# Batch 2's scores and first attend moved into batch 3's rank products; the third quarter of the calls reordered

**Profiler page.** How to read it: one execution, slowest core, us unless ns; L and a number is a source line. 1 busy time by engine, 2 the same in 40 slices (tenths; PEclk the granted TensorE clock), 3 DMA queues, 4 the chain that set the end, 5 groups by cost and what they waited for, 6 DMA issues and landing times.

```text
span 247.8 us, 8388 instructions; the slowest of 8 cores (242.7 to 247.8 us)
## 1 busy us (share of the span) xinstructions
PE 216.0 (87%) x3757; PEld 145.1 (59%) x3757; DVE 143.4 (58%) x285; ACT 126.5 (51%) x196; POOL 77.5 (31%) x105
## 2 busy tenths in 40 slices
PE   5497889999999869999969999899999977876962
PEld 5247767744487757696448774366796654432320
DVE  0484842340079653089754246627998796667594
ACT  2047142618758334845366373876955233696330
POOL 1000895102003351121830510443503416266005
PEclk9999999999999989999988999999999999999799
DMA  6989995998540002077000000000001001002004
GB/s 137 262 228 308 320 302 130 139 151 164 208 133 7 3 12 80 0 182 288 1 5 3 5 0 0 3 0 3 5 5 46 7 5 45 3 3 85 0 0 169
DMA packets 9299, 21.35 MB, mean 86 GB/s; under 512 B 672, under 2 KB 4896, under 8 KB 8624
## 3 DMA queue, kind: packets, MB, share of 16 engines
q1 hardware_dynamic: 8832, 17.68, 22.9%
q0 software_dynamic: 432, 3.15, 8.0%
HBM read 21.87 MB, written 2.10 MB: 97 GB/s over the span
## 4 chain that ended last, share of the span: by engine, by line
PE 70%; DVE 6%; issue 6%; DMA 5%; SPq 5%; POOL 5%; ACT 3%; DVEq 0%; ACTq 0%
PE half_a L901 10%; PE half_b L954 9%; PE half_a L918 9%; PE half_b L975 6%; PE half_a L814 5%; DMA agk<-in_AwT 5%; SPq L299 5%; POOL colsum L394 5%; PE half_b L814 4%; PE half_b L1004 4%; PE half_a L954 3%; PE half_b L918 3%; PE half_a L975 2%; PE half_a L1004 2%; PE half_a L846 2%
## 5 line engine op out<-in xcount | busy, mean ns | idle before, releaser
L954 PEld LDWEIGHTS half_b<-k_pad,q_exp 64*64 64x64 f32 x768 | 23.4, 135 | 4.7 <-issue 4.7
L954 PE MATMUL half_b<-k_pad,q_exp 64*64 64x32 f32 x768 | 24.8, 220 | 0.0
L425 POOL TENSOR_TENSOR probs<-probs,p_rs 128x512 f32<-128x512 f32 x12 | 12.4, 1047 | 38.8 <-DVE p_rs L1393 38.8
L975 PE MATMUL half_b<-pT,v_exp 32*32 32x32 f32 x1536 | 17.4, 194 | 6.5 <-issue 5.9
L975 PEld LDWEIGHTS half_b<-pT,v_exp 32*32 32x32 f32 x1536 | 15.3, 105 | 9.8 <-issue 9.0
L405 POOL TENSOR_SCALAR ve<-ssq 128x1 f32<-128x1 f32 x14 | 3.0, 217 | 47.9 <-ACT passed L558 47.7
L628 ACT ACTIVATE q_exp<-half_b,q_bias,q_scale 128x512 f32<-128x512 f32 x24 | 16.4, 790 | 2.9 <-PE half_b L814 2.9
L901 PE MATMUL half_a<-agk,norm_own 128*128 128x288 f32 x64 | 17.5, 426 | 0.0
L1271 DVE TENSOR_REDUCE k_nmax<-ctx_in 128x1 f32<-128x1024 f32 x4 | 4.9, 1216 | 20.4 <-DMA ctx_in<-in_ctx 20.4
L558 ACT ACTIVATE passed<-rows_x,nm 128x1024 f32<-128x1024 f32 x14 | 16.1, 1147 | 0.4
L918 PE MATMUL half_a<-bw,query_own 128*128 128x512 f32 x32 | 14.3, 599 | 0.7 <-ACT query_own L613 0.7
(11 more groups left out here) (237 smaller groups left out, 483.1 us busy)
## 6 DMA issues: line engine op xcount, KB each, us to landing
row_const<-in_rows SPq DMA_DIRECT2D x1, 2304.0 KB, 12.8
ctx_in<-in_ctx SPq DMA_DIRECT2D x4, 512.0 KB, 6.6
rows_x<-in_x SPq DMA_DIRECT2D x4, 512.0 KB, 12.9
agk<-in_AwT SPq DMA_DIRECT2D x1, 2048.0 KB, 12.2
bw<-in_BwT SPq DMA_DIRECT2D x1, 2048.0 KB, 21.1
out<-rows_x SPq DMA_DIRECT2D x8, 256.0 KB, 2.1
ctxT_own<-in_ctxT SPq DMA_DIRECT2D x3, 512.0 KB, 8.0
norm_own<-in_xT SPq DMA_DIRECT2D x3, 512.0 KB, 6.3
```

Of the source, the lines that this page charges most:

```text
L425: G.tensor_tensor(w, w, scale.unsqueeze(2).broadcast_to([P, TPB, 2 * HD]), ALU.mult).then_inc(w_done, 1)
L954: mm = nc.tensor.matmul(ps[c, i * 2 * HD:(i + 1) * 2 * HD], q_exp[b][c, t, :], k_pad[b % 2][c, t * HD:(t + 2) * HD], start=False, stop=(i ...
L975: mm = nc.tensor.matmul(ps[c, i * 2 * HD:(i + 1) * 2 * HD], v_exp[b][c, t, :], pT[b][c, t, :], start=True, stop=True)
```

**Old kernel.**

| | before |
|---|---|
| runs | 248.15 and 258.47 us, median 253.31 us |
| profiled execution | 249.65 us; span of its slowest core (core 0) 247.8 us |
| cores | 242.7 to 247.8 us, mean granted clock 0.978 to 0.991 |
| TensorE, matmul busy | 216.0 us, 87% |
| VectorE / ScalarE / GpSimd busy | 143.4 / 126.5 / 77.5 us |
| chain that ended last | TensorE 70%, VectorE 6%, issue 6%, DMA 5%, GpSimd 5%, ScalarE 3% |

**Reference program.**

```python
x = x + tanh(g_xattn[0]) * linear_attention(layernorm(x), ctx, ctx)   # softmax(q) @ (softmax(k)^T @ v)
x = x + tanh(g_ffn[0])   * low_rank(layernorm(x))                     # top 16 of 64 experts, rank 8 each
x = x + tanh(g_xattn[1]) * windowed_attention(layernorm(x), ctx)      # 8 heads, window of 16 positions
x = x + tanh(g_ffn[1])   * int8_mlp(layernorm(x))                     # quantize, gate/up, silu, quantize, down

# low_rank
gate  = scatter(softmax(topk(x @ Wq.T @ keys.T, 16)))                 # 64 per row
z     = (x @ A_w.T) * repeat(gate, 8)                                 # 512 per row: rank_down
out   = z @ B_w.T * 2                                                 # 1024 per row: rank_up
# windowed_attention, channels on rows, T = 1024 positions
q, k, v = Wq@x + bq, Wk@ctx + bk, Wv@ctx + bv                         # project_q, project_k, project_v
dots  = (q_t . k_win_t) / 4                                           # scores
out   = Wo @ (softmax(dots) . v_win_t) + bo                           # attend, project_o
```

**Modification.** Only the order of calls changes, and with `add_x(3)` the engine of one (GpSimd to VectorE, where the function already exists). No operation, tile or wait of any call is changed. In TensorE's list `project_q(2)` moves ahead of the last three `rank_down(3, ...)`, three groups of `scores(2, ...)` ahead of `rank_up(3, 0)`, and `attend(2, 0)` between the `rank_up(3, ...)`; the attends of batch 1 stand closer to, or between, rank products. The other engines' lists are reordered to fit. TensorE's part of the diff, and of the other engines the lines that matter most:

```diff
@@ -482,32 +482,31 @@
  rstd(3, 0)
  rstd(0, 3)
  weights(1, 0)
+ weights(1, 1)
  scale_gate(0)
  scale_up(0)
- weights(1, 1)
  weights(1, 2)
  weights(1, 3)
- add_x(3)
  rstd(2, 2)
  rstd(1, 3)
- rstd(3, 1)
  clip(0)
  smooth_inner(0)
+ rstd(3, 1)
  scale_gate(1)
- rstd(2, 3)
  weights(2, 0)
  scale_up(1)
  weights(2, 1)
  weights(2, 2)
+ rstd(2, 3)
  weights(2, 3)
  add_result(0, 0)
+ add_result(0, 1)
  weights(3, 0)
  weights(3, 1)
  weights(3, 2)
  weights(3, 3)
  clip(1)
  smooth_inner(1)
- add_result(0, 1)
  rstd(3, 2)
  scale_up(2)
  rstd(3, 3)
@@ -724,58 +723,58 @@
  norm3(0)
  exp_scores(1, 3)
  keep_x2(2)
+ keep_even(1, 0)
  copy_v(2)
+ round_numbers(0, 0)
+ exp_k(3)
  exp_q(3)
- exp_k(3)
- round_numbers(0, 0)
+ copy_k(3)
+ keep_even(1, 1)
+ copy_whole(0, 0)
+ round_numbers(0, 1)
  mean(2, 2)
- copy_k(3)
- keep_even(1, 0)
- keep_even(1, 1)
- round_numbers(0, 1)
- copy_whole(0, 0)
+ spread(2, 2)
+ keep_even(1, 2)
  copy_whole(0, 1)
- spread(2, 2)
+ norm2(2)
+ tanh_gate(0)
  keep_x1(3)
- keep_even(1, 2)
  mean(1, 3)
  spread(1, 3)
  keep_even(1, 3)
- norm2(2)
- tanh_gate(0)
- exp_routes(3)
+ round_numbers(0, 2)
  mean(3, 1)
  spread(3, 1)
- copy_zT(3)
  copy_q(2, 0)
  copy_q(2, 1)
+ exp_routes(3)
  norm3(1)
+ exp_scores(2, 0)
+ copy_zT(3)
+ exp_scores(2, 1)
+ exp_scores(2, 2)
+ copy_whole(0, 2)
+ output_scale(0)
+ round_numbers(1, 0)
+ keep_even(2, 0)
  keep_x2(3)
  mean(2, 3)
  spread(2, 3)
- exp_scores(2, 0)
- round_numbers(0, 2)
+ copy_v(3)
+ round_numbers(1, 1)
  norm2(3)
- copy_v(3)
- exp_scores(2, 1)
- exp_scores(2, 2)
+ exp_scores(2, 3)
  copy_q(3, 0)
+ keep_even(2, 1)
  copy_q(3, 1)
- round_numbers(1, 0)
- copy_whole(0, 2)
- output_scale(0)
- exp_scores(2, 3)
  exp_scores(3, 0)
...
@@ -1121,85 +1120,85 @@
  rank_up(2, 3)
  rank_up(2, 4)
  rank_up(2, 5)
+ attend(1, 0, FRONT)
  rank_up(2, 6)
+ attend(1, 0, BACK)
  rank_up(2, 7)
  project_v(2)
  spread_max(3)
- attend(1, 0, FRONT)
- attend(1, 0, BACK)
  attend(1, 1, FRONT)
  project_k(3)
+ attend(1, 1, BACK)
  keys_values(3)
- attend(1, 1, BACK)
  turn_whole(0, 0)
  out0(3)
  attend(1, 2, FRONT)
+ attend(1, 2, BACK)
  turn_whole(0, 1)
  gate_up(0, 0)
- attend(1, 2, BACK)
+ turn_x1(3)
+ gate_up(0, 1)
  attend(1, 3, FRONT)
+ rank_down(3, 0)
  attend(1, 3, BACK)
- turn_x1(3)
- rank_down(3, 0)
  rank_down(3, 1)
  rank_down(3, 2)
+ project_o(1)
  rank_down(3, 3)
  rank_down(3, 4)
+ project_q(2)
+ turn_whole(0, 2)
  rank_down(3, 5)
  rank_down(3, 6)
  rank_down(3, 7)
- project_o(1)
- gate_up(0, 1)
- project_q(2)
+ scores(2, 0, FRONT)
+ scores(2, 0, BACK)
+ scores(2, 1, FRONT)
+ scores(2, 1, BACK)
  turn_z(3)
+ scores(2, 2, FRONT)
+ scores(2, 2, BACK)
  rank_up(3, 0)
  rank_up(3, 1)
  rank_up(3, 2)
  rank_up(3, 3)
+ attend(2, 0, FRONT)
  rank_up(3, 4)
  rank_up(3, 5)
+ attend(2, 0, BACK)
  rank_up(3, 6)
  rank_up(3, 7)
- scores(2, 0, FRONT)
- scores(2, 0, BACK)
- scores(2, 1, FRONT)
- scores(2, 1, BACK)
  project_v(3)
- scores(2, 2, FRONT)
- scores(2, 2, BACK)
- turn_whole(0, 2)
+ scores(2, 3, FRONT)
+ scores(2, 3, BACK)
+ inner_down(0, 0)
  project_q(3)
- scores(2, 3, FRONT)
- attend(2, 0, FRONT)
- attend(2, 0, BACK)
+ inner_down(0, 1)
+ attend(2, 1, FRONT)
+ attend(2, 1, BACK)
  scores(3, 0, FRONT)
- scores(2, 3, BACK)
  scores(3, 0, BACK)
+ attend(2, 2, FRONT)
  scores(3, 1, FRONT)
  scores(3, 1, BACK)
- attend(2, 1, FRONT)
+ attend(2, 2, BACK)
+ turn_whole(1, 0)
  scores(3, 2, FRONT)
  scores(3, 2, BACK)
- inner_down(0, 0)
- attend(2, 1, BACK)
- inner_down(0, 1)
- scores(3, 3, FRONT)
- turn_whole(1, 0)
- attend(2, 2, FRONT)
- attend(2, 2, BACK)
  attend(2, 3, FRONT)
  turn_whole(1, 1)
  gate_up(1, 0)
+ scores(3, 3, FRONT)
+ attend(2, 3, BACK)
  gate_up(1, 1)
  scores(3, 3, BACK)
  attend(3, 0, FRONT)
- attend(2, 3, BACK)
  attend(3, 0, BACK)
  hold_early(1)
+ project_o(2)
+ attend(3, 1, FRONT)
+ attend(3, 1, BACK)
  hold_early(3)
- attend(3, 1, FRONT)
- project_o(2)
- attend(3, 1, BACK)
  attend(3, 2, FRONT)
  attend(3, 2, BACK)
  hold_clock(0)
@@ -1548,64 +1547,65 @@
  turn_values(1, 1)
  shift_scores(1, 3)
  turn_weights(1, 0)
+ turn_weights(1, 1)
+ sum_weights(1, 2)
+ sum_weights(1, 3)
  find_scale(0, 0)
  find_scale(0, 1)
- turn_weights(1, 1)
  shift_k(3)
- sum_weights(1, 2)
- sum_weights(1, 3)
- scale_kvs(3)
  turn_weights(1, 2)
  turn_weights(1, 3)
  keep_odd(1, 0)
+ scale_kvs(3)
  keep_odd(1, 1)
  norm_out0(3)
+ add_x(3)
  keep_odd(1, 2)
  gate_values(0)
+ up_values(0)
+ silu_product(0)
  keep_odd(1, 3)
  turn_values(2, 0)
+ find_scale(0, 2)
+ add_proj(1)
+ turn_values(2, 1)
  choose_top(3)
- add_proj(1)
  centre_z(3)
+ shift_scores(2, 0)
  choose_gate(3)
  gate_z(3)
- turn_values(2, 1)
- up_values(0)
- silu_product(0)
- find_scale(0, 2)
- shift_scores(2, 0)
- find_scale(1, 0)
+ shift_scores(2, 1)
  sum_weights(2, 0)
- shift_scores(2, 1)
  shift_scores(2, 2)
  turn_weights(2, 0)
  sum_weights(2, 1)
+ find_scale(1, 0)
  sum_weights(2, 2)
  find_scale(1, 1)
- turn_values(3, 0)
+ keep_odd(2, 0)
  turn_weights(2, 1)
...
```

More of the change, by code:

```diff
@@ L755, in _ @@
             spread(2, 3)
-            exp_scores(2, 0)
-            round_numbers(0, 2)
+            copy_v(3)
+            round_numbers(1, 1)
             norm2(3)
-            copy_v(3)
-            exp_scores(2, 1)
-            exp_scores(2, 2)
+            exp_scores(2, 3)
             copy_q(3, 0)
+            keep_even(2, 1)
             copy_q(3, 1)
-            round_numbers(1, 0)
-            copy_whole(0, 2)
-            output_scale(0)
-            exp_scores(2, 3)
             exp_scores(3, 0)
-            keep_even(2, 0)
-            keep_even(2, 1)
-            round_numbers(1, 1)
             copy_whole(1, 0)
+            keep_even(2, 2)
             exp_scores(3, 1)
+            copy_whole(1, 1)
             exp_scores(3, 2)
-            copy_whole(1, 1)
+            keep_even(2, 3)
             exp_scores(3, 3)
-            keep_even(2, 2)
-            keep_even(2, 3)
             tanh_gate(1)
@@ L1588, in _ @@
             shift_scores(2, 3)
[L1589 to L1592, removed]
+            turn_values(3, 0)
             sum_weights(2, 3)
@@ L1595, in _ @@
             result(0, 1)
+            turn_values(3, 1)
+            turn_weights(2, 3)
             keep_odd(2, 1)
-            turn_weights(2, 3)
+            shift_scores(3, 0)
+            shift_scores(3, 1)
+            sum_weights(3, 0)
+            keep_odd(2, 2)
+            turn_weights(3, 0)
+            sum_weights(3, 1)
             shift_scores(3, 2)
-            sum_weights(3, 0)
-            sum_weights(3, 1)
+            turn_weights(3, 1)
+            gate_values(1)
             sum_weights(3, 2)
-            gate_values(1)
-            turn_weights(3, 0)
-            turn_weights(3, 1)
             shift_scores(3, 3)
+            keep_odd(2, 3)
             turn_weights(3, 2)
-            keep_odd(2, 2)
-            keep_odd(2, 3)
             sum_weights(3, 3)
```

**Predicted.** From 114 to about 217 us the chain was taken to run almost wholly over TensorE, its idle time and clock. Gain 3.5 - 0.8 - 0.5 + 0.3 = 2.5 us from 249 us gave 246.5 us, range 243.0 to 250.5 us.

**Outcome.** Change in run time: +4.7%.

| | before | after |
|---|---|---|
| median of all executions | 258.13 us (248.15 to 270.74, 10) | 261.84 us (260.25 to 276.32, 11) |
| after / before, executions that can be compared | 1 | 1.047, 95% interval 1.040 to 1.054: **slower** |
| profiled execution | 249.65 us | 262.32 us |
| its cores | 242.7 to 247.8 us, clock 0.978 to 0.991 | 250.7 to 260.5 us, clock 0.926 to 0.984 |

Forecast were 246.5 us and a range of 243.0 to 250.5 us.

What follows compares the result with a forecast made beforehand.

Steps and rivals of the forecast that it cites:

- turn_z(3) ends up some 0.8 us late: ScalarE's 5.46 us of query copies ahead of exp_routes(3) make turn_z(3) some 0.8 us late, booked as a loss.
- counted as nothing: With fewer holes TensorE's clock of 0.91 between 120 and 140 us may rise; no gain booked.
- The 2.13 us gap goes, because the weights come earlier: In batch 1's attends, earlier weights and rank products standing between remove a 2.13 us gap.
- The 0.68 us wait ahead of rank_up(3) goes: TensorE's 0.68 us wait for z before rank_up(3) goes, since scores now stand in front of it.
- The 0.31 us gap: The gap before the last of batch 1's attends, 0.31 us, should be removed.
- The wait for batch 3's queries shrinks, project_q(3) waits 0.5 us: The 0.39 us query wait shrinks; batch 3's squares and norm, behind more ScalarE work, make project_q(3) wait about 0.5 us.
- About 0.3 us back: Of the 1.02 us gap in batch 3's attends, about 0.3 us is won as batch 2's work is out of the way.
- The strongest way to the other side: ScalarE's queue ahead of keep_x2(3) delays batch 3's norm by 4 to 5 us; TensorE runs dry near 175 us; about 251.5 us.

Runs made afterwards that it cites:

- all three waits filled: The changed kernel with idle matmuls on TensorE: 10 ahead of turn_z(3), 5 ahead of project_q(3), 4 ahead of scores(3, 0); 272.53 us median, no time that can be compared.

**Why the prediction was wrong.**

**The main cause.** The forecast was 2.5 us faster; the kernel got 4.7% slower, some 12 us. The largest part is a collision that the new order makes: GpSimd's `scale_gate(1)`, a 128x1024 product of 2.13 us, begins at the moment at which VectorE scales batch 3's gate. That small tensor_scalar took 2.18 us instead of 0.31 us, TensorE stood still for 2.39 us ahead of turn_z(3), and in all 8 cores its granted clock then fell to half. With that one GpSimd call behind `weights(2, 0)`, and all else of the change kept, the kernel took 254.5 us, beside 262.0 us for the changed kernel and 252.2 us for the kernel before in the same comparison. Put alone into the old order, by one idle GpSimd instruction, the collision made the kernel before 1.9% slower (interval 0.9 to 2.9%).

**Where the 12 us are.** TensorE's lists are the same again up to the first `rank_up(2)` product and from `project_o(3)` on. From the one to the other went by:

| profiled execution of | cores | us |
|---|---|---|
| the kernel before | 8 | 95.5 to 98.5 |
| the changed kernel, cores with the first fall of the clock only | 2 | 104.1 and 104.9 |
| the changed kernel, cores with both falls | 6 | 108.0 to 109.2 |
| the changed kernel with the GpSimd call moved, cores without a fall | 6 | 97.7 to 98.5 |
| the same, cores with the first fall | 2 | 102.8 and 103.0 |

In the slowest core of the changed kernel against one without a fall, the wait ahead of turn_z(3) is 1.9 us longer (2.39 against 0.53 us). From the start of turn_z(3) to the attend behind the first 8 rank products, 10.5 us went by (162.26 to 172.75) against 6.4 us in a core that stays at the full clock, with the GpSimd call moved or with the wait filled: 4.1 us for the first fall. From the score group at 192.56 us to the first gate product at 204.34 us, 11.8 us went by against 7.9 us in a core without a fall: 3.9 us for the second. That is 9.9 of the 10.7 us that this stretch is longer in the slowest core than it was before (109.2 against 98.5 us). Of the 12.7 us between the two slowest cores, 1.1 us were there before the stretch began (115.40 against 114.31 us), behind a lower clock between 90 and 100 us (0.70 against 0.83), ahead of all that the change moves on TensorE. The last product of the kernel took 3.41 us at half clock, against 1.90 us before; two more of the 8 cores have that. That these two parts come from the change is not shown. So the waits themselves are the small part, and the clock is the large one.

**"turn_z(3) ends up some 0.8 us late."** This is the term that failed, and with it the clock behind it, for which no cost was booked. TensorE waited 2.39 us there and then lost 4.1 us more at the lower clock. The mechanism named was ScalarE's 5.46 us of query copies ahead of exp_routes(3). Without the collision the wait is 0.53 us, and even there it is not ScalarE alone: in a core without a fall ScalarE's exponentials of the routing follow the copies and are done at 156.5 us, but VectorE first finishes the maximum and subtraction of batch 2's first score group, which the change puts ahead of choose_gate(3), and takes them up at 157.3 us. The collision was not looked for. GpSimd and VectorE were read as separate queues, although in the kernel before a GpSimd instruction of 0.19 us took 0.53 us beside VectorE's product.

**The clock was "counted as nothing".** The prediction asked what each wait costs while it lasts and not what TensorE runs at afterwards. It hoped that fewer holes would lift the 0.91 near 130 us, which happened (1.00 in the changed kernel; `project_k(3)` and `keys_values(3)` took 1.96 and 2.03 us instead of 3.24 and 2.42 us, 1.7 us that the sum left out), and did not ask whether a new hole would lower the clock elsewhere. With the 2.39 us filled by idle matmuls and the stall left in, the same scores took 2.06 instead of 3.63 us, in all six cores at the full clock of the two runs with that wait filled. The Trainium skill, "TensorE: Matmul & The Clock Gate", "What's actually happening", says that half rate is the default and that activity releases it. By that rule the trace agrees in the first fall, which came in all 8 cores behind the wait of 2.39 us; behind shorter waits the clock fell in some cores and not in others.

**"The 2.13 us gap goes, because the weights come earlier."** Misread. In the row the gap was put down to issue, not to a weight, and it stands inside an attend, not ahead of it. In the changed kernel a gap of 0.89 us is still inside that attend, and 0.35 and 0.25 us follow ahead of project_k(3) and out0(3), 1.49 us in all: 0.6 us were won instead of 2.13. What fills these gaps, no run here shows.

**"The 0.68 us wait ahead of rank_up(3) goes."** Right: the scores stand in front of it, and rank_up follows them without a wait. The 0.31 us gap is gone as well.

**"The wait for batch 3's queries shrinks, project_q(3) waits 0.5 us."** The first went the wrong way and the second was half the size: 0.80 us for the queries where it was 0.39 us (the sum had booked all 0.39 us as won), and 1.09 us for the norm. The norm's wait is set by ScalarE's list: with norm2(3) one call earlier it was 0.28 us. In the six cores without a fall, with the GpSimd call moved, the waits above 0.2 us between 172 and 212 us sum to 3.2 to 4.8 us, against 2.5 to 3.4 us in the 8 cores of the kernel before. This takes back what the earlier part won: with the GpSimd call moved, the cores without a fall need 97.7 to 98.5 us for the whole stretch against 95.5 to 98.5 us before. Seven of those 8 had the clock of 0.91 near 130 us; the one that did not took 95.5 us. Going by that one core, the new order is some 2 us longer at the full clock throughout, and only the clock won near 130 us makes up for it: without the collision it has no gain to show where 2.5 us were forecast.

**"About 0.3 us back" of the 1.02 us gap in batch 3's attends.** Not so: the gap is 0.74 to 1.29 us in the 8 cores of the changed kernel, where it was 1.02 to 1.29 us, and the gap ahead of it, 0.21 to 0.48 us before, is 0.86 to 1.29 us. The profile puts both down to issue.

**The strongest way to the other side** was named as a late norm of batch 3, 4 to 5 us, with 251.5 us. TensorE waited 1.09 us for the norm; the time went past 251.5 us by another road.

**What stays open.** The second fall was in six of eight cores of the changed kernel, in five when it was run again, and in none with the GpSimd call moved, though the waits ahead of it (1.09 and 0.80 us) were the same; with those two waits taken away a wait of 1.26 us inside the scores came up and the clock fell in six cores. So the waits alone do not say in which cores it falls, and no profiled execution of the new order has all 8 cores at the full clock through this stretch.

**What to carry to other kernels.**

A wait of TensorE can have two prices, its length and the clock behind it: read the granted clock in windows on every core, and before an order is changed, ask ahead of which calls TensorE will stand still in the new one. When a small VectorE instruction lies on TensorE's path, look at what GpSimd runs in those nanoseconds, and put GpSimd's long products behind it, not beside it. When a gap is put down to issue, do not book it as won by moving data earlier.

**What the runs showed of the hardware that was not expected.**

- A VectorE tensor_scalar of 128x64 took 2.18 us beside a GpSimd product that started in the same 10 ns, and 2.32 us beside one that started 0.16 us ahead; it takes 0.31 us alone. With starts up to 0.03 us apart, whichever row came first, it was VectorE that was held up.
- Score products on quarters of the array (64x64 tiles) at 1.2 GHz take 3.63 us for 64, against 2.06 us at 2.4 GHz. In the changed kernel the clock stayed low all through such a group in seven of eight cores, and in all eight into the 8 rank products behind it, which took 4.80 to 5.71 us against 3.70 us. With the collision put into the old order, where no scores stand between, 16 rank products took 8.6 to 10.1 instead of 7.13 us.
- The clock can fall in some cores of an execution and not in others behind the same waits: with the GpSimd call moved, waits of 0.16 and 0.53 us stood in all 8 cores and two of them fell, which made 102.8 and 103.0 us of a stretch that took the others 97.7 to 98.5 us.
- Idle matmuls kept the clock where they stood; with all three waits filled a fall came elsewhere in three of four cores, to 0.83 to 0.91 at 205 to 225 us, behind issue gaps of up to 1.76 us in one of them.
